# A transformer layer on eight cores: attention by query blocks outermost, other stages as items between its matmuls

**Profile.** One profiled execution on the slowest core, in us unless ns is written; L12 is line 12 of the kernel. 1 busy time (PEld: TensorE's weight loads), 2 busy tenths in 40 slices (PEclk: granted clock), 3 DMA queues, 4 the chain that ended last, 5 costly groups with the idle time before them and its releaser, 6 DMA issues.

```text
span 2159.6 us, 72631 instructions; the slowest of 8 cores (2124.8 to 2159.6 us)
## 1 busy us (share of the span) xinstructions
PE 1987.0 (92%) x26600; PEld 1098.5 (51%) x26600; DVE 1129.4 (52%) x2128; ACT 1356.2 (63%) x1755; POOL 1209.3 (56%) x1300
## 2 busy tenths in 40 slices
PE   5999999998989999979899999997999999999885
PEld 3455555544545555544444555554454555555342
DVE  5544444378544544439644454452975454545384
ACT  2377777855367777765426777776442777777560
POOL 0467677644167767735225677764433776677260
PEclk9999999999999999999888999999999999999995
DMA  9110000467211212178411122116851221211804
GB/s 227 51 21 13 13 15 10 111 165 215 89 31 54 77 52 61 52 197 241 140 60 31 51 63 69 51 61 177 222 188 50 51 61 51 71 51 52 225 1 166
DMA packets 52734, 193.58 MB, mean 90 GB/s; under 512 B 6446, under 2 KB 6574, under 8 KB 52146
## 3 DMA queue, kind: packets, MB, share of 16 engines
q1 hardware_dynamic: 42482, 153.27, 20.6%
q0 software_dynamic: 9920, 35.68, 10.5%
HBM read 163.75 MB, written 58.72 MB: 103 GB/s over the span
## 4 chain that ended last, share of the span: by engine, by line
PE 73%; DVE 11%; issue 6%; DMA 5%; ACT 4%; POOL 1%; DVEq 0%; SPq 0%; ACTq 0%; POOLq 0%
PE ps L448 25%; PE ps L498 18%; PE ps L434 12%; PE ps L399 10%; ACT PT L766 4%; DVE xu L845 2%; PE ps L411 2%; DMA xu<-x 2%; DVE st6b L851 2%; DMA xr<-x_d 2%; PE ps L377 1%; DVE st6b L852 1%; PE ps L591 1%; DMA xa<-x 1%; DVE t L865 1%
## 5 line engine op out<-in xcount | busy, mean ns | idle before, releaser
L766 ACT ACTIVATE PT<-ps 128x1024 bf16<-128x1024 f32 (+3 forms) x1280 | 1094.3, 895 | 340.4 <-PE ps L434 319.4
L448 PE MATMUL ps<-PT,ones_b 64*64 64x512 bf16 (+3 forms) x5120 | 717.0, 354 | 30.3 <-DVE rb L827 23.8
L448 PE MATMUL ps<-PT,vsb 64*64 64x512 bf16 (+3 forms) x5120 | 716.7, 354 | 15.1 <-issue 4.2
L498 PE MATMUL ps<-uT,wqkb 64*64 64x512 bf16 x7168 | 483.3, 380 | 6.6 <-DVE t1b L818 5.5
L1052 POOL TENSOR_TENSOR qks<-qks,ropeB_s 128x512 f32<-128x512 f32 x256 | 329.5, 1287 | 222.4 <-DVE t1b L818 222.4
L448 PEld LDWEIGHTS ps<-PT,ones_b 64*64 64x64 bf16 x5120 | 318.3, 105 | 158.0 <-issue 103.7
L448 PEld LDWEIGHTS ps<-PT,vsb 64*64 64x64 bf16 x5120 | 318.1, 105 | 136.7 <-issue 81.5
L1068 POOL TENSOR_SCALAR_AFFINE_SELECT PT<-PT 128x256 bf16<-128x256 bf16 x512 | 205.7, 410 | 219.4 <-ACT PT L766 216.0
L826 DVE COPY nrm<-ps 128x512 f32<-128x512 f32 x128 | 88.5, 691 | 441.7 <-PE ps L448 425.6
L498 PEld LDWEIGHTS ps<-uT,wqkb 64*64 64x64 bf16 x7168 | 232.8, 107 | 141.7 <-issue 47.0
L434 PE MATMUL ps<-qk1q,qk1k 64*64 64x512 bf16 (+3 forms) x2560 | 245.8, 357 | 27.6 <-ACT PT L766 22.9
(11 more groups left out here) (100 smaller groups left out, 1905.1 us busy)
## 6 DMA issues: line engine op xcount, KB each, us to landing
xa<-x SPq DMA_DIRECT2D x64, 512.0 KB, 5.2
xu<-x SPq DMA_DIRECT2D x50, 512.0 KB, 19.6
xr<-x_d SPq DMA_DIRECT2D x48, 512.0 KB, 3.6
out<-xr SPq DMA_DIRECT2D x48, 512.0 KB, 2.8
x_d<-xu SPq DMA_DIRECT2D x42, 512.0 KB, 9.2
wqkb<-wqk POOLq DMA_DIRECT2D x32, 512.0 KB, 6.4
wvb<-wv POOLq DMA_DIRECT2D x16, 512.0 KB, 14.1
wob<-wo POOLq DMA_DIRECT2D x16, 512.0 KB, 16.5
```

Source lines behind the costliest of these rows:

```text
L448: ins = e.matmul(bank(4 + total)[64 * h:64 * h + 64, sg:512], ones_b[r, :] if total else vsb[r, v:v + 64], PT[I % NPT][r, 512 * h + sg:512 ...
L498: ins = e.matmul(bank(6 + w)[m:m + 64, :], wqk[P % 2][rr, col:col + 64], uT[rr, c * S + qb * 512:c * S + qb * 512 + 512], start=(x == 0), ...
L766: e.activation(dst, src, AF.Exp, bias=-CSHIFT, scale=0.125).then_inc(s_exp, 1)
```

**Timings so far.**

| | before |
|---|---|
| time, median of 3 runs | 2140.66 us (2139.59 to 2142.59) |
| span of the profiled execution, slowest core | 2159.6 us (cores 2124.8 to 2159.6) |
| PE busy | 1987.0 us, 92% |
| ACT busy | 1356.2 us, 63% |
| POOL busy | 1209.3 us, 56% |
| DVE busy | 1129.4 us, 52% |
| granted TensorE clock of the slowest core | 0.965 |
| chain of waits | PE 73%, DVE 11%, issue 6%, DMA 5% |

**Computes.**

```python
x = x + attn(layernorm(x))      # x: 32 x 2048 x 1024, 16 heads of 64
#   qkv = x @ W_qkv.T; rotary positions on q and k; causal softmax(q k / 8) v; @ W_o.T
x = x + ffn(layernorm(x))
#   z = layernorm(x) * ln_g + ln_b; z_bn = batchnorm(mean of z over the sequence)
#   probs = softmax(z_bn @ Wr + br); idx = argmax; gate = its probability   (8 experts, one for a sequence)
#   y = (relu(z @ W_down[idx] + b_down[idx]) @ W_up[idx] + b_up[idx]) * gate
```

**Change tried.** Query blocks become the outermost loop of attention: for each of the 16 blocks of 512 tokens (four sequences of four), all eight head pairs. K of all eight pairs and V of the sequence stay in SBUF, Q only for one block. All other work is cut into items: T (transposing a tile), V, Q (Q and K of a pair and block), O (output projection of a tile), R (router), Z (transposing a normalised tile), H and Y (down and up projection). One planner goes through all sequences, and fixes the order on all five engines. The weights are cast to bf16 in device memory at the start, and loaded again from there for each block. V, O, the transposes and H use 64-row matmuls as Q did. Q and K are copied from PSUM before the rotation, the copy being on ScalarE for some items and on VectorE for others; the normalisation of attention and the running sum move from GpSimd to VectorE; the normalised tile is made on GpSimd, stored to device memory and read back. The exponential buffers are 6 instead of 10.

```diff
+NPT = 6
+AR = 10
+QR = 3
+UNITS = {"T": 4, "V": 16, "Q": 16, "O": 16, "R": 1, "Z": 4, "H": 8, "Y": 2}
...
+def quad(w):
+    return max(w / 2.4, 108) + 3
...
+        if b < nblk - 1:
+            return (q7 + T[0] + T[1] + O[:1] + T[2] + T[3] + Q[0] + O[1:2] + Q[1] + O[2:3] + Q[2]
+                    + O[3:] + Q[3] + V[0] + Q[4] + V[1] + Q[5] + V[2] + Q[6] + V[3])
+        z, h = [[] for _ in range(4)], [[] for _ in range(4)]
+        if s > 0:
+            for tb in range(4):
+                n0 = 16 * (s - 1) + 4 * tb
+                z[tb] = [("Z", n0 + t) for t in range(4)]
+                h[tb] = [("H", 4 * (s - 1) + tb)] + [("Y", n0 + t) for t in range(4)]
+        return (q7 + T[0] + T[1] + O[:1] + T[2] + T[3] + Q[0] + O[1:2] + z[0] + Q[1] + O[2:3]
+                + h[0] + Q[2] + O[3:] + z[1] + Q[3] + h[1] + V[0] + Q[4] + z[2] + V[1] + Q[5]
+                + h[2] + z[3] + Q[6] + h[3])
...
+        act = (kind in "VH" or (kind in "QT" and (sc == 0 or b < 2))
+               or (kind == "Z" and m >= TAIL and m % 2 == 1))
+        on_act.append(act)
+        perform("act" if act else "dve", "ev" + kind, m, pe + LATE, EVACUATION[kind])
...
+    def second_ready():
+        if not pend:
+            return NEVER
+        if closing(pend[-1]) and group_of(pend[-1]) >= 2:
+            if ("norm", group_of(pend[-1]) - 2) not in done:
+                return NEVER
+        return pend_end + FENCE
...
+    def choose(ts, goal):
+        rS, rF, r2, r1 = (ts[a] <= pe + 60 for a in "SF21")
+        backlog = sc - nxt
+        late = backlog >= NPT - 2
+        if rF and did < goal - BEHIND and backlog < NPT - 1:
+            return "F"
+        if rS and exp_end.get(sc - 1, 0) - pe < LATE + 300 + NEAR:
+            return "S"
+        if r2 and (backlog >= 3 or not rF or did >= goal):
+            return "2"
+        if rF and did < goal and not late:
+            return "F"
+        if r2:
+            return "2"
+        if r1 and (late or did >= goal or not rF):
+            return "1"
+        if rF and did < goal + AHEAD:
+            return "F"
+        for a, r in (("S", rS), ("1", r1), ("F", rF)):
+            if r:
+                return a
+        return None
+
+    for n in range(4):
...
-    STEPS = [(p, qb, j) for p in range(NPAIR) for qb in range(NQB)
-             for j in range(4 * qb + 4)]
...
-    x1_d = nc.dram_tensor("x1_d", [S, D], F32).ap()
+    wqk16_d = nc.dram_tensor("wqk16_d", [NPAIR, 128, 2 * DC * 128], BF16).ap()
+    wv16_d = nc.dram_tensor("wv16_d", [2, 128, DC * 512], BF16).ap()
+    wo16_d = nc.dram_tensor("wo16_d", [2, 128, DC * 512], BF16).ap()
+    x1_d = nc.dram_tensor("x1_d", [2, S, D], F32).ap()
+    z_d = nc.dram_tensor("z_d", [2, S, D], BF16).ap()
...
+    kk = sb("kk", [128, NPAIR * S], BF16)
+    qq = sb("qq", [128, NPAIR * 512], BF16)
+    PT = [sb(f"PT{i}", [128, 1024], BF16) for i in range(NPT)]
+    xr = [sb(f"xr{i}", [128, D], F32) for i in range(4)]
+    vsb_at = top[0]
+    vsb = sb("vsb", [128, NT * D], BF16)
     uT_at = top[0]
-    uT = sb("uT", [128, DC * S], BF16)
...
-            for c in range(DC):
-                ins = e.transpose(dst[:, c * 128:(c + 1) * 128],
-                                  src[:, c * 128:(c + 1) * 128], ident[:, :])
...
+        def turn_tile(src, pair, lo, hi, done):
+            for c in range(2 * lo, 2 * hi):
+                for m in range(0, 128, 64):
+                    for k in range(2):
+                        rr = slice(64 * k, 64 * k + 64)
+                        ins = e.transpose(bank16(pair + k)[m:m + 64, 64 * c:64 * c + 64],
+                                          src[rr, 128 * c + m:128 * c + m + 64],
+                                          ident[rr, 64 * k:64 * k + 64])
+            if hi == 4:
...
+        def vmm(k, m, lo, hi):
+            B, nb, h = m // 4, m % 4 // 2, m % 2
+            if lo == 0:
+                wait_turned(e, "T", 4 * B + 3)
+                wait_w(e, nb, w_load("V", B))
+                wait_pair(e, OF_ITEM[k])
+            if lo == DC:
+                e.wait_ge(s_half, HALF_NO[k])
+            for x in range(lo, hi):
+                c, second = x % DC, x // DC
+                for m0 in range(0, 128, 64):
+                    for k2 in range(2):
+                        w = k2 ^ second
+                        rr = slice(64 * k2, 64 * k2 + 64)
+                        tok = c * 512 + (2 * h + w) * 128 + m0
+                        ins = e.matmul(bank(PAIR_OF[k] + w)[m0:m0 + 64, :], uT[rr, tok:tok + 64],
+                                       W[nb][rr, c * 512:(c + 1) * 512],
+                                       start=(x == 0), stop=(x == 2 * DC - 1),
+                                       skip_group_check=True)
+                if x == DC - 1:
+                    ins.then_inc(s_half, 1)
+                if x == 2 * DC - 1:
+                    ins.then_inc(s_V, 1)
+
...
+        for turn in PLAN["PE"]:
+            for op in turn:
+                if op[0] == "S":
+                    scores(op[1])
+                elif op[0] == "1":
+                    pv_first(op[1])
+                elif op[0] == "2":
+                    pv_second(op[1], op[2])
...
+        def ev_q(m):
+            e.wait_ge(s_Q, m + 1)
+            if m >= QR:
+                e.wait_ge(s_radd, 2 * (m - QR) + 2)
+            e.copy(qk32[m % QR][:, :], bank(PAIR_OF[PLACE[("Q", m)]], 2)).then_inc(s_evQa, 1)
+
...
-        def qkev(m, b):
-            k = m % TPP
-            qb = k // 2
-            e.wait_ge(s_qk, m + 1 if m % NTIL < TPP else m // 2 * 2 + 2)
-            if m >= 2:
-                e.wait_ge(s_rope, m - 1)
-            e.stream_shuffle(qks[m % 2][:, :], bank(b), SHUF16)
-            e.tensor_mul(t1b[m % 2][:, :], bank(b),
-                         ropeA[:, qb * 512:qb * 512 + 512]).then_inc(s_qkev, 1)
...
+        def rope(m):
+            wait_out(e, "Q", m)
+            if m % NPAIR == 0:
+                e.wait_ge(s_rp, 32 * (m // NPAIR + 1))
+            for w in range(2):
+                half = slice(512 * w, 512 * w + 512)
+                if m:
+                    e.wait_ge(s_radd, 2 * m - 1 + w)
+                e.stream_shuffle(qks[w][:, :], qk32[m % QR][:, half], SHUF16).then_inc(s_shuf, 1)
+            for w in range(2):
+                half = slice(512 * w, 512 * w + 512)
+                e.wait_ge(s_shuf, 2 * m + 1 + w)
+                e.tensor_mul(qk32[m % QR][:, half], qk32[m % QR][:, half],
+                             ropeA[:, :]).then_inc(s_rope, 1)
+
...
+        def norm(G):
+            e.wait_ge(s_rb, G + 1)
+            if G >= AR:
+                e.wait_ge(s_O, 4 * ((G - AR) // NPAIR + 1))
+            slot = G % AR * 512
+            e.tensor_mul(aT[:, slot:slot + 512], nrm[G % 2][:, :],
+                         rb[G % 2][:, :]).then_inc(s_norm, 1)
...
+                e.scalar_tensor_tensor(acc[:, :], x[:, :], rs2[:, n % 4:n % 4 + 1], acc[:, :],
+                                       ALU.mult, ALU.add).then_inc(s_acc, 1)
...
-            e.tensor_mul(aT[:, p * S + qb * 512:p * S + qb * 512 + 512],
-                         nrm[G % 2][:, :], rb[G % 2][:, :]).then_inc(s_norm, 1)
...
+        def make_z(n):
+            x = xr[RING_OF[("O", n)] % 4]
+            e.wait_ge(s_rs2, n + 1)
+            if n:
+                e.wait_ge(s_sz, 16 * n)
+            e.tensor_scalar(zb[:, :], x[:, :], mv2[:, 2 * (n % 4):2 * (n % 4) + 1],
+                            rs2[:, n % 4:n % 4 + 1], ALU.subtract, ALU.mult).then_inc(s_zb, 1)
...
+        for P in (2, 3, 4, 5, 6, 7, 0, 1):
+            e.dma_start(out=wqk16_d[P], in_=wqk_d[P]).then_inc(s_cvq[P], 16)
+        for nb in range(2):
+            e.dma_start(out=wo16_d[nb], in_=wo_d[nb]).then_inc(s_cvo[nb], 16)
+        for nb in range(2):
+            e.dma_start(out=wv16_d[nb], in_=wv_d[nb]).then_inc(s_cvv[nb], 16)
...
+        def load_zin(m):
+            s, r = tile_of(m)
+            e.wait_ge(s_sz, 16 * (m + 1))
+            if m < TAIL:
+                if m >= 2:
+                    e.wait_ge(s_Z, m - 1)
+                e.dma_start(out=zin[m % 2][:, :], in_=z_d[s % 2, r, :]).then_inc(s_zin[m % 2], 16)
```

More of the change, by code:

```diff
@@ L32 @@
 SHUF16 = list(range(16, 32)) + list(range(16))
[L35 to L40, removed]
-    ns = len(steps)
-    def width(i):
[L44 to L60, removed]
-    for i in range(ns):
[L62 to L159, removed]
-            nxt += 1
[L161 to L165, removed]
@@ new lines, with item_order, interval @@
+LOADS = {"W": 9000, "wqk": 5500, "rope_ld": 5000}
+UNIT, EXP0, LATE, BACK, FENCE = 216, 175, 310, 110, 260
+AHEAD, BEHIND, NEAR, WINDOW = 24, 16, 216, 128
+BORROW = (16, 0, -8, 8)
+NEVER = 1e18
+def quad(w):
+    return max(w / 2.4, 108) + 3
+def item_order(nseq, nblk):
+    NB = nseq * nblk
+    def interval(B):
+        b, s, up = B % nblk, B // nblk, B + 1
+        more = up < NB
+        T = [[("T", 4 * up + t)] if more else [] for t in range(4)]
```

(258 more changed lines are left out.)

1678 lines of the change are left out of this document (888 added, 790 removed).

**Predicted.** TensorE was taken to bound the kernel: 1725 us of units plus about 50 for transposes gave 1777 us, 1930 at 92% filled; start (35) and tail (45) made 2010 us, range 1930 to 2130.

**Effect.** New time over old: 1.1315, so slower.

The changed kernel takes 2422.88 us (2412.57 to 2429.93) against 2140.12 us, a ratio of 1.1315 (95% interval 1.1278 to 1.1353). The forecast was 2010 us, in 1930 to 2130.

What follows compares the result with a forecast made beforehand.

Steps and rivals of the forecast that it cites:

- Six units in 1.29 us, about 1725 us of columns, ScalarE and VectorE below TensorE: TensorE: units of four 64-row, 512-column matmuls, 0.215 us each, near 1725 us before; ScalarE near 1340, VectorE about 1430 after.
- Transposes in 64-blocks add about 50 us: Tile transposes on TensorE: four units per tile instead of eight short matmuls, about 50 us in all, so 1777 us.
- The change removes the stage borders, and 92% of the stream is filled: TensorE's stream: 3.8 units of other work per attention step instead of 1.5, covering waits; 92% filled takes 1930 us.
- The start, where weights cross memory twice, adds about 35 us, the tail about 45: Both ends: start about 35 us; tail (routing, gather, the last tiles' additions) about 45 us; 2010 us in all.
- The strongest way to slower: the fixed order stalls where a real duration differs from the planned one, above all on VectorE in the first query blocks, and the ratio of before stays, 2200 us: Five engines in fixed order: stalls keep the ratio 2140/1725, so 1777 us becomes 2200 us; chance of slower 0.16.
- 75 us of VectorE and 72 of TensorE: A first query block: VectorE busy about 75 us where TensorE has 72, though VectorE stays under TensorE over the whole.

**Why the prediction was wrong.**

**The main cause.** The kernel got slower because TensorE waits more, 746 us on one core instead of 448, for the same matmul columns (1640 and 1666 us). Of the 298 us more, 169 fall into the steady stream between the first exponential and the last, 86 into the start and 43 into the end. Putting all work between the attention matmuls took no waiting away: a whole sequence in the steady state has 416 us of columns and 108 us of waiting in the old order, 408 and 136 in the new. Runs account for about 130 us of the 283 us lost: 57 with nine of the twelve weight casts left out, 73 with the slow GpSimd operation cut to a quarter and the order made again on measured durations and hand-overs. The two were not run together.

**"Six units in 1.29 us, about 1725 us of columns, ScalarE and VectorE below TensorE."** Right. VectorE was busy 1403 us where 1430 were forecast, ScalarE 1347 where 1340 were. The columns were counted somewhat high (1666 us by the trace).

**"Transposes in 64-blocks add about 50 us."** Wrong, and small. A unit of a transposed tile, eight small matmuls, takes 0.11 us or less and not 0.215. In the changed kernel three such units start within 0.32 us (1210.53 to 1210.85), so a tile costs 0.43 us at most, no more than its eight matmuls did (0.45 by their starts):

```profile
1210.53 0.38 PE L804 MATMUL ps<-ident_s,zin 64*64 64x64 bf16 x24
1210.85 0.25 PE L993 MATMUL ps<-qq,kk 64*64 64x128 bf16 x4
```

**"The change removes the stage borders, and 92% of the stream is filled."** This is the step that failed. It took every wait of the old kernel for one that a border or missing filler causes. The V and output stages of the old kernel had hardly any (8 and 4 us of waiting before their matmuls in one sequence); 75 of its 108 us stood at the scores and the values product. The new order has 77 us there, with more than twice the filler in each step, and new waits at the filler itself, above all at Q and K and the feed-forward. From the first exponential to the last, 1585 of 2150 us were columns: 74%, not 92%. The old kernel filled 79% there and 82% where attention ran undisturbed, so 92% stood above anything that it had reached. By this step alone the middle waits 411 us longer than forecast (565 instead of 154).

Three things were found at work in it. First, the order is fixed in advance and its hand-overs were too short (0.26 us planned between the two turns of the values product, where the trace shows 0.36): the order made again on longer ones took 56 of the 130 us that TensorE waited ahead of the second turns, and gained 33 us in all. Second, GpSimd took 3.77 us at the least for an operation planned at 1.25; with a quarter of its columns the kernel gained 32 us, with the true duration (and a few others) in the plan 33. Third, the granted clock: the changed kernel has 328 us at half clock on core 0 where the old one has 99, and by the clock records it cost the matmuls of the middle 70 us instead of 16; no run held the clock up to test it. The clock fell where TensorE stood idle, to 0.50 from 60 to 100 us, and was still 0.50 for the first 32 matmuls behind that (100 to 120 us). The Trainium skill, "TensorE: Matmul & The Clock Gate", section "What's actually happening", says that the half clock is the default and that activity releases it; the trace agrees in this stretch, with 0.50 in the idle 60 to 100 us and 0.86 from 120 to 140 us, once matmuls run again.

**"The start, where weights cross memory twice, adds about 35 us, the tail about 45."** Both too low. The start waits 95 us; nine casts left out take 53 of it away and bring the first exponential from 136 to 84 us. Smaller cast packets alone did nothing (6 us). The end, after the last exponential, waits 86 us instead of 43. The chain of waits there has a batch of loads first, then one normalised tile after another through GpSimd and device memory:

```profile
2299.32 16.66 DMA zin<-z_d
...
2345.72 3.79 POOL zb L1447
2349.57 1.97 DMA z_d<-zb
2351.70 4.48 POOL zb L1447
2356.24 2.21 DMA z_d<-zb
2358.57 2.60 DMA zin<-z_d
```

The slow GpSimd operation is not what holds the end: with a quarter of its columns the end waited 88 us on the same core, and on that run's slowest core the chain began with such a load again, of 14.29 us. No run changed the loads.

**"The strongest way to slower: the fixed order stalls where a real duration differs from the planned one, above all on VectorE in the first query blocks, and the ratio of before stays, 2200 us."** The right mechanism, given 0.16, and too small. It assumed that the new order could not be worse than the old one. The place was half right. Where the forecast had 75 us of VectorE and 72 of TensorE, the first blocks of the last three sequences have 76 to 78 us of VectorE and 67 to 69 of columns, and last about 100 us. But the last query blocks wait longer still: 201 us in the four sequences, against 145 in the first blocks.

**What stays open.** With the quarter tile and the order made again on measured durations and hand-overs, the middle still waits 102 us more than before, about 45 of them the half clock. They stand no longer at attention's own matmuls, which wait 22 us less than in the old kernel, but at what was put between them: 51 us more ahead of Q and K, 30 ahead of the transposes, 24 ahead of the router and the feed-forward, 17 ahead of the output projection. The profile of that run names loads of Q and K weights for 13 us of it, and the rotation of K for 21 us of the scores' waits; the cause of the rest was not isolated. More switches between kinds of work (1212 in one sequence instead of 805) are a candidate that no run tested.

**What to carry to other kernels.**

Before filling gaps, count where the waits of the old kernel stand: columns streamed against time, stage by stage; a stage that already streams has nothing to give to a merge, and a share filled that the old kernel reached nowhere needs a reason of its own. An order fixed in advance on several engines is only as good as its durations and hand-overs, and one slow operation on a quiet engine (50% busy here) reaches TensorE through what stands behind it. A preparation pass must be priced as the first thing on the path: here nine of 12 casts cost 57 us, since they filled the DMA engines while the first tiles waited.

**What the runs showed of the hardware.**

GpSimd needs 3.77 us at the least for subtract-and-multiply by two columns of scalars on 1024 float32 to bf16, and 1.21 us on 256: by elements, near 3.7 to 4.7 ns each, where its tensor product on 512 takes 1.27 us, 2.5 ns each.

VectorE's product of two SBUF tiles (L1212, 512 columns) takes 0.68 us alone (median of 22) and 1.42 us when it starts behind GpSimd's tensor product (L1421) and overlaps it (68). When it starts ahead of GpSimd's addition (L1432, 62) it takes 0.68 us, and the addition 1.53 us instead of 1.26. When it starts inside GpSimd's normalised tile (L1447) it takes 0.68 us in the median (41), and the tile its usual 3.78. In the rows below, two products run in 1.27 us inside the tile's 4.73 us, and two take 1.99 us beside GpSimd's product:

```profile
1307.26 1.27 DVE L1212 TENSOR_TENSOR qk<-qk,ropeA_s 128x512 f32<-128x512 f32 x2
...
1315.85 1.26 POOL L1421 TENSOR_TENSOR qks<-qks,ropeB_s 128x512 f32<-128x512 f32 x1
...
1316.28 1.99 DVE L1212 TENSOR_TENSOR qk<-qk,ropeA_s 128x512 f32<-128x512 f32 x2
```

The Trainium skill, "SBUF — State Buffer", section "Who interferes with whom", says that a VectorE instruction with two SBUF inputs contends with a GpSimd instruction that reads SBUF, and that the second to issue waits for the first. The trace agrees for GpSimd's tensor product and addition, and disagrees where VectorE's product starts inside GpSimd's tensor-scalar form; here the measurement decides.

While casts in device memory and ordinary loads were both queued, they took turns packet by packet (170 and 171 in 30 us, and 466 and 462 with the casts cut into smaller packets). The Trainium skill, "DMA: Bandwidth & Descriptors", section "Queues, rings and completion order", says that a DMA engine goes round its queues at packet granularity; the trace agrees.
